# Ending every block without GpSimd's DMA drain, and loading two tiles of head 1 in the attention stage

## The chip, the cores and the metric

The kernel runs on the 8 cores of one Trainium2 chip, one launch, no communication between cores: each core computes half of the 1024 rows of one of the 4 batches. The metric is the device time of the slowest core in microseconds (us). Engines: PE (TensorE), DVE (VectorE), ACT (ScalarE), POOL (GpSimd), SP (SyncE, which only issues transfers here).

## The reference, cut to what matters

```
x = x + xattn(layernorm(x), ctx, ctx)      # 16 heads of 64; 1024 queries, 1601 keys; biases on q, k, v and out
    a = softmax(q k^T / 8);  o = a v;  o @ Wo + bo
x = x + ffn(layernorm(x))                  # gate, up (512 -> 1408), silu(gate) * up, down
    every linear quantises x and w to FP4 in blocks of 16 along the contracted dimension
```

All products keep float32 accuracy: an operand is split into a high and a low part, and three (or, in attention, arranged) products of the parts are summed.

## The kernel before, in words

Four stages, each a block with its own instruction stream for each engine: `project`, `attend`, `project_out`, `ffn`. At a block's end every engine drains and meets the others in a barrier: each adds to a gather semaphore, POOL waits for all of them and then releases them. POOL's own drain stands ahead of its wait.

`project` makes keys, values and queries of all heads and stores their parts to DRAM (`k_parts`, `v_parts`, `q_parts`), through a ring of four `front.stage` buffers: ACT and DVE fill one, SP stores it, and ACT waits for a store to land before it fills that buffer again. The last eight of these blocks are the queries (here q0 to q7, lines L588, L690 and the store L398). Between them PE already does the row maxima of head 0 and the first five of head 1 (`unit_product`, L230), so that `attend` can begin with scores at once. For that, head 0's tiles and some of head 1's are read back from DRAM within `project`. The tiles of head 0 and head 1 lie in `front_arena`, those of the third ring place (`att_key_a`, `att_val`, ...) in memory of `attend`; head h uses ring place h mod 3.

A head needs: `key_b` and `query_c` for its row maxima (semaphore `kc_loaded`); `key_a`, `query_a`, `query_b` for its scores (`kq_loaded`); `val` for weighing (`v_loaded`); and its row maxima, placed as two rows of `query_b` by two small transfers from `front_nmax_rows` (`place_max`, L224, semaphores `first_placed` for head 0 and `max_placed` after). For head 0 POOL issues these two at the end of `project`, for the later heads SP does in `attend`.

In `attend` the work of PE is a fixed list over 16 x 13 tiles (head, block of 128 keys). Tile e's turn is: one item of the next head's maxima, scores of tile e+2 (two products, L905 and L906), weighing of tile e (L916, L926). So scores of tile 13, the first of head 1, stand in the turn of tile 11. Before them PE waits:

```
if t == 0:
    pe.wait_ge(kq_loaded[par], key_a_queries(h))
    pe.wait_ge(*front.placed(h))
```

SP has one list for all its transfers of `attend`. Before: it waits until all stores of `project` have landed, loads all of head 2 (`load(2)`, `load_val(2)`), the bias `bv`, and then waits for the maxima of head 1 and places them; from there on, for each head, loads of the head two further on and then the maxima of the next.

Of the kernel before, what the change touches and what calls it, by code (L numbers as in the profile page):

```python
# [25 lines left out]
HEADS, DH = 16, 64  # L26
# [221 lines left out]
def project(nc, x, ctx_t, wq, bq, wk, bk, wv, mask, gu, down, q_parts, k_parts, v_parts, packed, front, ident):  # L248
# [13 lines left out]
    queries = [(j, mb, 0) for j in (4, 5) for mb in range(MB)]  # L262
# [46 lines left out]
    with ExitStack() as ctx:  # L309
# [31 lines left out]
        turned, t_hi, t_lo = m.sem("turned"), m.sem("t_hi"), m.sem("t_lo")  # L341
        a_loaded = [m.sem(f"a_loaded{i}") for i in range(A_RING)]
        quant_step, snapped, packed_done = m.sem("quant_step"), m.sem("snapped"), m.sem("packed_done")
        block = ctx.enter_context(nc.Block())

        def ctx_cols(c):

# [3 lines left out]
        @block.sync  # L351
        def _(sp):
            def load_w(j):
                _, src, half = HALVES[j]
                sp.wait_ge(w_lo, DK * j)
                sp.dma_start(wraw[:], src.rearrange("(k p) n -> p k n", p=P)[:, :, half * HALF:(half + 1) * HALF]
                             ).then_inc(w_loaded, 16)

            def load_ctx(c):
                k0, n = ctx_cols(c)  # L360
                if c >= 2:
                    sp.wait_ge(ctx_lo, DK * (c - 1))
                sp.dma_start(raw[:, c % 2, :, 0:n], ctx_t.rearrange("(k p) n -> p k n", p=P)[:, :, k0:k0 + n]
                             ).then_inc(ctx_loaded[c % 2], 16)

            def landed(before):

                for i in range(ST):
                    sp.wait_ge(stored[i], 16 * len(range(i, before, ST)))

            def copy_queries(o):
                st = stage[number[o] % ST][:].bitcast(F32)
                sp.dma_start(first.query_c[0:DH, :].bitcast(F32), st[0:DH, 0:SEQ]).then_inc(front.first_query, 16)
                for par in range(2):
                    tiles, rows = front.head(par), slice(par * DH, (par + 1) * DH)
                    if par == 1:
                        sp.dma_start(tiles.query_c[0:DH, :].bitcast(F32), st[rows, 0:SEQ]).then_inc(front.queried, 16)
                    for half in range(2):
                        sp.dma_start(tiles.query_a[half * DH:(half + 1) * DH, :].bitcast(F32), st[rows, 0:SEQ]
                                     ).then_inc(front.queried, 16)  # L380
                    sp.dma_start(tiles.query_b[0:DH, :].bitcast(F32), st[rows, BANK:BANK + SEQ]
                                 ).then_inc(front.queried, 16)

            def store(o):
                j, i, c = outs[o]
                kind, _, half = HALVES[j]
                sp.wait_ge(o_lo, o + 1)
                if o == first_out[4]:
                    copy_queries(o)
                st = stage[number[o] % ST][:].bitcast(F32)  # L390
                if kind == "v":
                    dst, src = v_parts[half, i], st
                else:
                    k0, n = KC[c] if kind == "k" else (0, SEQ)
                    rows = (k_parts if kind == "k" else q_parts).rearrange("s (m p) n -> m p s n", p=P)
                    dst = rows[half * MB + i, :, :, k0:k0 + n]
                    src = st.rearrange("p (s n) -> p s n", s=2)[:, :, 0:n]
                sp.dma_start(dst, src).then_inc(stored[number[o] % ST], 16)  # L398

            _, src, half = HALVES[0]  # L400
            for k in range(DK):
                rows = slice(k * P, (k + 1) * P)
                sp.dma_start(wraw[:, k, :], src[rows, half * HALF:(half + 1) * HALF]).then_inc(first_w[k], 16)
                sp.dma_start(raw[:, 0, k, 0:KC[0][1]], ctx_t[rows, 0:KC[0][1]]).then_inc(first_ctx[k], 16)
            load_ctx(1)
            for n, src in (("k", bk), ("q", bq)):
                sp.dma_start(bias[n][:], src.rearrange("(m p) -> p m", p=P), allow_slow_non_contiguous=True
                             ).then_inc(b_loaded, 16)
            load_ctx(2)
            load_w(1)  # L410
            sp.dma_start(front.mask_raw[Front.MASK_ROW:Front.MASK_ROW + 1, :], mask).then_inc(front.mask_loaded, 16)
            load_ctx(3)
            for o in range(NO):
                if o in number:
                    store(o)
                if o == first_out[4] - 1:

                    sp.wait_ge(made, first_out[4])
                    landed(first_out[3])
                    front.load_key_b(sp, 0, first, k_parts, 0)  # L420
                if o == first_out[4]:
                    front.load_key_a(sp, 0, first, k_parts, 0)
                    front.load_val(sp, 0, first, v_parts, 0)
                    front.load_key_b(sp, 1, front.head(1), k_parts, 1)
                if outs[o] == queries[4]:
                    front.load_key_a(sp, 1, front.head(1), k_parts, 1)
                if outs[o] == queries[6]:
                    front.load_val(sp, 1, front.head(1), v_parts, 1)
                if o == first_out[1]:

                    sp.wait_ge(ctx_lo, DK * len(KC))
                    sp.dma_start(xraw, x.rearrange("(t p) n -> p t n", p=P)).then_inc(x_loaded, 16)
                for what, j in beside[o]:
                    if what == "w" and j + 1 < len(HALVES):
                        load_w(j + 1)
# [286 lines left out]
def attend(nc, q_parts, k_parts, v_parts, bv, wo, o_all, wo_raw, front, ident):  # L722
# [43 lines left out]
    with ExitStack() as ctx:  # L766
# [27 lines left out]
        o_copied, l_copied, inv_made, o_biased = (  # L794
            m.sem(n) for n in ("o_copied", "l_copied", "inv_made", "o_biased"))
        bv_loaded, wo_loaded = m.sem("bv_loaded"), m.sem("wo_loaded")
        block = ctx.enter_context(nc.Block())

        def use_of(what, head):

# [14 lines left out]
        def _(pool):  # L815
# [18 lines left out]
            for h in range(HEADS):  # L834
                for t in range(1, pooled(h)):
# [12 lines left out]
                    if h > 0 and t == OUT_AT + 3:  # L848
                        add_bias(h - 1)
            add_bias(HEADS - 1)  # L850

        @block.sync
        def _(sp):
            def load(h):
                par, feats = h % HEAD_RING, slice(h * DH, (h + 1) * DH)
                tiles = heads[par]
                front.load_key_b(sp, par, tiles, k_parts, h)
                sp.dma_start(tiles.query_c[0:DH, :].bitcast(F32), q_parts[0, feats, :]).then_inc(kc_loaded[par], 16)
                front.load_key_a(sp, par, tiles, k_parts, h)
                for half in range(2):  # L860
                    sp.dma_start(tiles.query_a[half * DH:(half + 1) * DH, :].bitcast(F32), q_parts[0, feats, :]
                                 ).then_inc(kq_loaded[par], 16)
                sp.dma_start(tiles.query_b[0:DH, :].bitcast(F32), q_parts[1, feats, :]).then_inc(kq_loaded[par], 16)

            def load_val(h):
                front.load_val(sp, h % HEAD_RING, heads[h % HEAD_RING], v_parts, h)

            def place_max(h):

                sp.wait_ge(c_freed, use_of("turn_max", h) + 1)  # L870
                front.place_max(sp, h % HEAD_RING, heads[h % HEAD_RING], nmax_rows[h % 2], max_placed[h % HEAD_RING])

            for i in range(Front.STAGES):
                sp.wait_ge(front.stored[i], 16 * len(range(i, Front.BLOCKS, Front.STAGES)))
            for h in range(1, HEADS):
                ahead = h + HEAD_RING - 2
                if ahead < HEADS:
                    if ahead >= HEAD_RING:

                        sp.wait_ge(scored, (ahead - HEAD_RING + 1) * KT)  # L880
                    load(ahead)
                    if ahead >= HEAD_RING:
                        sp.wait_ge(lo_weighed, (ahead - HEAD_RING + 1) * KT)
                    load_val(ahead)
                if h == 1:
                    sp.dma_start(bv_all, bv.rearrange("(o n) -> o n", o=1).to_broadcast([P, FEATS])
                                 ).then_inc(bv_loaded, 16)
                place_max(h)

            sp.dma_start(wo_raw[:], wo.rearrange("(k p) n -> p k n", p=P)).then_inc(wo_loaded, 16)  # L890
            sp.wait_ge(wo_loaded, 16)
# [271 lines left out]
def project_out(nc, o_all, wo_raw, x, bo, packed, gate_up, down, x1, xt, first, ident):  # L1163
# [19 lines left out]
    with ExitStack() as ctx:  # L1183
# [20 lines left out]
        pool_round, down_lo = m.sem("pool_round"), m.sem("down_lo")  # L1204
        quantised = [m.sem(f"quantised{t}") for t in range(XT)]
        quant = Quantiser(m, nc, DIM, quant_step, 2)
        block = ctx.enter_context(nc.Block())

        def use_of(kind, i):
            return uses.index((kind, i))  # L1210
# [20 lines left out]
        def _(pool):  # L1231
# [29 lines left out]
            turner.scale(pool, 9, items[9])  # L1261
            for n in (7, 8, 9):
                low_of_down(n)

        @block.tensor
        def _(pe):
# [123 lines left out]
def ffn(nc, packed, gate_up, down, x1, xt, out, first, ident):  # L1390
# [40 lines left out]
    with ExitStack() as ctx:  # L1431
# [11 lines left out]
        turned, t_hi, t_lo = turner.turned, turner.hi, turner.lo  # L1443
        quant_step, snap_step, h_ready, down_made, y_ready, stored = (
            m.sem(n) for n in ("quant_step", "snap_step", "h_ready", "down_made", "y_ready", "stored"))
        block = ctx.enter_context(nc.Block())
        QS = 7

        def wide(s):
# [235 lines left out]
```

## Time and profile before

| what | us |
|---|---|
| median of 3 runs (691.17 to 692.2) | 691.66 |
| the profiled execution's own time | 692.63 |
| span of its slowest core (core 2), first to last instruction | 690.8 |
| the other cores' spans | 683.7 to 689.6 |
| end of `project`'s last product to first score of `attend`, core 2 | 209.79 to 215.74 |
| first score of head 1, core 2 | 233.92 |

PE is busy 91% of the span, and in the attention stage without a pause. The time outside the span (1.8 us) is what the execution takes beyond the first and last instruction. All times in rows count from the first instruction of that core.

### The profile page before, as it was taken

How to read it: one execution, taken by the hardware profiler on the slowest of the kernel's cores; microseconds unless marked ns; L12 is line 12 of the kernel's file. 1: busy time of each engine (PE TensorE's matmuls, PEld its weight loads, DVE VectorE, ACT ScalarE, POOL GpSimd, SP SyncE). 2: the span in 40 equal slices, each digit the busy share in tenths (PEclk: the TensorE clock that was granted, in tenths of full speed). 3: DMA queues.
4: the chain of work that ended last, by engine and by line, in shares of the span. 5: the costliest groups of instructions: out<-in, count | busy, mean ns of one | idle time of the engine just before them, and what ended most of it. 6: DMA issues, size and time to landing. Idle time of an engine off the chain costs nothing. (4 is left out here: it accounts for less than half of the span.)

```text
span 690.8 us, 9738 instructions; the slowest of 8 cores (683.7 to 690.8 us)
## 1 busy us (share of the span) xinstructions
PE 630.7 (91%) x3151; PEld 521.0 (75%) x3151; DVE 548.8 (79%) x1007; ACT 348.2 (50%) x636; POOL 450.9 (65%) x394
## 2 busy tenths in 40 slices
PE   4989899879886999999999999999998975899997
PEld 4889788667764777777777777777767864799996
DVE  3399599998865988888888899888746889867675
ACT  4343223232314877777778788777875241222221
POOL 2028486585945987787777787777855565865752
PEclk9999999999998999999999999999998997999999
DMA  7979868679898956566666655654212000000001
GB/s 165 327 255 234 306 223 281 229 237 322 225 250 219 217 126 137 129 131 151 152 152 152 140 124 131 135 131 103 66 58 77 1 0 1 0 1 1 2 1 61
DMA packets 63461, 97.62 MB, mean 141 GB/s; under 512 B 6065, under 2 KB 43058, under 8 KB 63410
## 3 DMA queue, kind: packets, MB, share of 16 engines
q1 hardware_dynamic: 61122, 88.34, 47.8%
q0 software_dynamic: 2288, 8.66, 4.4%
q8 instruction: 25, 0.41, 0.3%
q14 instruction: 26, 0.21, 0.1%
HBM read 63.87 MB, written 32.00 MB: 139 GB/s over the span
## 5 line engine op out<-in xcount | busy, mean ns | idle before, releaser
L846 POOL TENSOR_TENSOR att_acc<-att_acc,att_p_hi 128x512 f32<-128x512 f32 x157 | 202.2, 1288 | 36.6 <-ACT att_p_hi L988 17.8
L988 ACT ACTIVATE att_p_hi<-att_s_bank 128x512 fp32r<-128x512 f32 x208 | 124.9, 601 | 63.0 <-PE att_s_bank L906 57.7
L1021 DVE TENSOR_TENSOR att_p_lo<-att_s_bank,att_p_hi 128x512 fp32r<-128x512 f32 x208 | 140.0, 673 | 13.2 <-ACT att_s_bank L990 12.2
L990 ACT ACTIVATE att_s_bank<-att_s_bank 128x512 f32<-128x512 f32 x208 | 124.8, 600 | 0.0
L240 DVE TENSOR_REDUCE front_pmax<-att_c_bank 128x1 f32<-128x512 f32 x175 | 117.4, 671 | 5.7 <-PE att_c_bank L230 5.7
L465 POOL TENSOR_TENSOR proj_a<-proj_a,proj_magic 128x1024 f32<-128x1024 f32 (+1 forms) x19 | 40.0, 2103 | 67.3 <-DVE proj_magic L657 67.1
L525 PE MATMUL proj_obank<-proj_w_hi,front_arena 128*128 128x512 f32 x208 | 69.0, 409 | 2.1 <-DVE front_stage L688 2.1
L525 PE MATMUL proj_obank<-front_arena,proj_w_hi 128*128 128x384 f32 (+2 forms) x224 | 60.9, 354 | 6.9 <-DVE front_stage L690 6.9
L905 PE MATMUL att_s_bank<-front_arena 128*128 128x512 f32 x143 | 60.2, 421 | 6.2 <-PEq L309 5.9
L906 PE MATMUL att_s_bank<-front_arena 128*128 128x512 f32 x143 | 57.2, 400 | 0.0
L916 PE MATMUL att_o_bank<-att_p_hi,front_arena 128*128 128x512 f32 x143 | 56.8, 398 | 0.0
L926 PE MATMUL att_l_bank<-att_p_lo,front_arena 128*66 128x512 f32 x143 | 54.7, 394 | 0.0
L230 PE MATMUL att_c_bank<-front_arena 128*128 128x512 f32 x115 | 47.1, 411 | 3.5 <-DVE front_nmax_rows L1035 3.3
L525 PEld LDWEIGHTS proj_obank<-proj_w_hi,front_arena 128*128 128x128 f32 x208 | 40.6, 195 | 12.4 <-DVE front_stage L688 2.6
L525 PEld LDWEIGHTS proj_obank<-front_arena,proj_w_hi 128*128 128x128 f32 x224 | 42.8, 198 | 8.4 <-DVE front_arena L611 4.0
L525 PE MATMUL proj_obank<-proj_w_lo,front_arena 128*128 128x512 f32 x104 | 42.3, 407 | 0.0
L588 ACT ACTIVATE front_stage<-proj_obank,proj_bk 128x384 fp32r<-128x384 f32 (+2 forms) x32 | 18.8, 594 | 46.2 <-DMA dram_k_parts<-front_stage 41.1
L525 PE MATMUL proj_obank<-front_arena,proj_w_lo 128*128 128x384 f32 (+2 forms) x112 | 39.3, 351 | 0.0
L905 PEld LDWEIGHTS att_s_bank<-front_arena 128*128 128x128 f32 x143 | 27.4, 192 | 15.7 <-issue 7.3
L586 ACT ACTIVATE front_stage<-proj_obank 128x512 fp32r<-128x512 f32 x26 | 15.1, 597 | 47.6 <-DMA dram_v_parts<-front_stage 30.9
L1471 POOL TENSOR_TENSOR kept_hidden<-kept_hidden,ffn_magic 128x384 f32<-128x384 f32 (+1 forms) x16 | 15.0, 940 | 34.6 <-DVE ffn_magic L1603 34.6
L230 PEld LDWEIGHTS att_c_bank<-front_arena 128*128 128x128 f32 x115 | 22.1, 192 | 18.2 <-DVE front_nmax_rows L1035 7.6
(234 smaller groups left out, 1607.3 us busy)
## 6 DMA issues: line engine op xcount, KB each, us to landing
dram_v_parts<-front_stage SPq DMA_DIRECT2D x26, 512.0 KB, 4.2
front_arena<-dram_k_parts SPq DMA_DIRECT2D x33, 400.5 KB, 6.6
front_arena<-dram_v_parts SPq DMA_DIRECT2D x11, 832.0 KB, 9.4
dram_k_parts<-front_stage SPq DMA_DIRECT2D x16, 384.0 KB, 4.2
proj_a<-in_w_gate_up POOLq DMA_DIRECT2D x11, 512.0 KB, 6.6
front_arena<-dram_q_parts SPq DMA_DIRECT2D x36, 128.0 KB, 7.3
att_val<-dram_v_parts SPq DMA_DIRECT2D x5, 832.0 KB, 8.9
dram_q_parts<-front_stage SPq DMA_DIRECT2D x8, 512.0 KB, 10.4
```

The costliest lines, as they stand in the source:

```text
L230: return nc.tensor.matmul(bank[:], tiles.query_c[:, qt * P:(qt + 1) * P], tiles.key_b[:, c * self.WIDE:(c + 1) * self.WIDE], start=True, s ...
L240: return self.nc.vector.tensor_reduce(self.pmax[h % 2][:, qt, c:c + 1], bank[:], AX.X, ALU.max)
L465: nc.gpsimd.tensor_tensor(slot, slot, mag, ALU.add).then_inc(snapped, 1)
L525: last = nc.tensor.matmul(bank[:, 0:n], lhs, rhs, start=(k == 0 and s == v == 0), stop=(k == DK - 1 and s == 1))
L846: nc.gpsimd.tensor_tensor(acc[h % 2][:], acc[h % 2][:], p_hi[e % HI_RING][:].bitcast(F32), ALU.add).then_inc(summed, 1)
L905: nc.tensor.matmul(bank[:], tiles.key_a[:, keys], tiles.query_a[:], start=True, stop=False)
L906: nc.tensor.matmul(bank[:], tiles.key_b[:, keys], tiles.query_b[:], start=False, stop=True).then_inc(scored, 1)
L916: nc.tensor.matmul(o_bank[h % O_RING][:], heads[h % HEAD_RING].val[:, t, 0:2 * DH], p_hi[e % HI_RING][:], start=(t == 0), stop=(t == KT - ...
L926: nc.tensor.matmul(l_bank[0:ROW, :], heads[h % HEAD_RING].val[:, t, DH:DH + ROW], p_lo[e % LO_RING][:], start=(t == 0), stop=(t == KT - 1) ...
L988: nc.scalar.activation(p_hi[e % HI_RING][:], s_bank[e % S_RING][:], ACT.Exp, scale=DH ** -0.5).then_inc(hi_made, 1)
L990: nc.scalar.activation(s_bank[e % S_RING][:], s_bank[e % S_RING][:], ACT.Exp, scale=DH ** -0.5).then_inc(exped, 1)
L1021: nc.vector.tensor_tensor(p_lo[e % LO_RING][:], s_bank[e % S_RING][:], p_hi[e % HI_RING][:].bitcast(F32), ALU.subtract).then_inc(lo_made, 1)
```

## The change

The first pair of lines of the diff stands in all four stages. Three things change. First, all four blocks are opened with `no_gpsimd_drain=True`: POOL's drain at a block's end is not there any more, POOL goes straight to its wait in the barrier, and the other engines drain and then add to the gather semaphore in an instruction of its own. In two places POOL now waits for its own last operations by a semaphore instead. Second, `key_a` of head 1 (two transfers of 400.5 KB) and `val` of head 1 (832 KB) are no longer issued between the query stores of `project`, but in `attend`, behind `key_b` and `query_c` of head 2. Third, the wait for the stores of `project` stands behind `key_b` of head 2 and ahead of `query_c` instead of ahead of everything.

```diff
-        block = ctx.enter_context(nc.Block())
+        block = ctx.enter_context(nc.Block(no_gpsimd_drain=True))
...
-                if outs[o] == queries[4]:
-                    front.load_key_a(sp, 1, front.head(1), k_parts, 1)
-                if outs[o] == queries[6]:
-                    front.load_val(sp, 1, front.head(1), v_parts, 1)
...
             add_bias(HEADS - 1)
+            pool.wait_ge(o_biased, HEADS)
...
                 front.load_key_b(sp, par, tiles, k_parts, h)
+                if h == 2:
+                    for i in range(Front.STAGES):
+                        sp.wait_ge(front.stored[i], 16 * len(range(i, Front.BLOCKS, Front.STAGES)))
                 sp.dma_start(tiles.query_c[0:DH, :].bitcast(F32), q_parts[0, feats, :]).then_inc(kc_loaded[par], 16)
+                if h == 2:
+                    front.load_key_a(sp, 1, heads[1], k_parts, 1)
+                    load_val(1)
                 front.load_key_a(sp, par, tiles, k_parts, h)
...
-            for i in range(Front.STAGES):
-                sp.wait_ge(front.stored[i], 16 * len(range(i, Front.BLOCKS, Front.STAGES)))
...
                 low_of_down(n)
+            pool.wait_ge(down_lo, 4)
```

How the change moves SP's list: these are its rows from the reading back of head 0 to the placing of head 1's maxima, in the kernel before. `front_arena<-dram_k_parts ... x2` is a `key_a`, the same without x2 a `key_b`, `front_arena<-dram_v_parts` a `val`; `dram_q_parts<-front_stage` is a query store.

```order
L201 DMA front_arena<-dram_k_parts 64x1602
L398 DMA dram_q_parts<-front_stage 128x2x512 [waits proj_o_lo] x4
L207 DMA front_arena<-dram_k_parts 64x1602 x2
L398 DMA dram_q_parts<-front_stage 128x2x512 [waits proj_o_lo] x2
L213 DMA front_arena<-dram_v_parts 128x13x128
L398 DMA dram_q_parts<-front_stage 128x2x512 [waits proj_o_lo]
L309 UNCONDITIONAL_BRANCH
L852 UNCONDITIONAL_BRANCH [waits barrier_Pool_Activation_PE_DVE_SP_release]
L201 DMA att_key_b<-dram_k_parts 64x1602 [waits front_stored2,front_stored3,front_stored1,front_stored0]
L858 DMA att_query_c<-dram_q_parts 64x512
L207 DMA att_key_a<-dram_k_parts 64x1602 x2
```

Behind these come `query_a` (two), `query_b`, `val` of head 2, `bv`, and the two transfers that place head 1's maxima. And the changed kernel, the same stretch through to these two:

```order
L398 DMA dram_q_parts<-front_stage 128x2x512 [waits proj_o_lo] x7
L309 UNCONDITIONAL_BRANCH
L849 UNCONDITIONAL_BRANCH [waits barrier_Pool_Activation_PE_DVE_SP_release]
L201 DMA att_key_b<-dram_k_parts 64x1602
L858 DMA att_query_c<-dram_q_parts 64x512 [waits front_stored2,front_stored3,front_stored1,front_stored0]
L207 DMA front_arena<-dram_k_parts 64x1602 x2
L213 DMA front_arena<-dram_v_parts 128x13x128
L207 DMA att_key_a<-dram_k_parts 64x1602 x2
L864 DMA att_query_a<-dram_q_parts 64x512 x2
L866 DMA att_query_b<-dram_q_parts 64x512
L213 DMA att_val<-dram_v_parts 128x13x128
L887 DMA front_stage<-in_bv 128x1024
```

Three transfers left the row of query stores and stand now ahead of eight others, and all of them ahead of the two that place head 1's maxima (L224, waiting for `att_c_freed`). On POOL, at the end of the attention stage, the last two biases (`kept_o_all`) were followed by the barrier:

```order
L842 TENSOR_TENSOR att_acc<-att_p_hi 128x512 [waits att_c_filled,att_hi_made]
L846 TENSOR_TENSOR att_acc<-att_acc,att_p_hi 128x512 [waits att_summed,att_hi_made] x7
L831 TENSOR_TENSOR kept_o_all<-kept_o_all,front_stage 128x4x64 [waits att_c_freed] x2
L766 UNCONDITIONAL_BRANCH
L1230 UNCONDITIONAL_BRANCH [waits barrier_Pool_Activation_PE_DVE_SP_gather]
```

In the changed kernel a wait for these two stands there (the drain, which only waits, is not listed in either):

```order
L838 TENSOR_TENSOR att_acc<-att_p_hi 128x512 [waits att_c_filled,att_hi_made]
L842 TENSOR_TENSOR att_acc<-att_acc,att_p_hi 128x512 [waits att_summed,att_hi_made] x7
L827 TENSOR_TENSOR kept_o_all<-kept_o_all,front_stage 128x4x64 [waits att_c_freed] x2
L762 UNCONDITIONAL_BRANCH [waits att_o_biased]
L1231 UNCONDITIONAL_BRANCH [waits barrier_Pool_Activation_PE_DVE_SP_gather]
```

Nothing else moved: PE, DVE and ACT have the same work in the same order.

## Rows read from the trace of the kernel before

**Rows 1.** Two cores: span, mean granted share of TensorE's clock.
```profile
core 2: 690.8 us, clock 0.965
...
core 4: 688.6 us, clock 0.968
```

**Rows 2.** Timeline of core 2's PE (start us, us): stage's start, head 1's first score.
```profile
209.40 0.40 PE L525 MATMUL proj_obank<-proj_xt_hi,proj_w_lo 128*128 128x512 f32 x1
215.74 0.77 PE L905 MATMUL att_s_bank<-front_arena 128*128 128x512 f32 x1 [5.94 <-PEq L309]
...
233.92 0.44 PE L905 MATMUL att_s_bank<-front_arena 128*128 128x512 f32 x1
```

**Rows 3.** First barrier (L309), core 2: duration ns, start us.
```profile
L309 POOLq DRAIN  x1: 7874/7874/7874, 207.4 to 207.4; - x1
...
L309 SPq DRAIN  x1: 128/128/128, 213.0 to 213.0; - x1
```

**Rows 4.** POOL's transfers of head 0's maxima (L224), core 2.
```profile
L224 POOL DMA_DIRECT2D front_arena<-front_nmax_rows x2: 529/536/544, 207.0 to 207.5; - x2
...
DMA to landing us min/median/max: 5.9/6.4/6.9
```

**Rows 5.** SP of core 2, timeline: start us, issue us, transfer.
```profile
211.33 1.60 SPq L398 DMA_DIRECT2D dram_q_parts<-front_stage  x1
218.53 0.45 SPq L201 DMA_DIRECT2D att_key_b<-dram_k_parts  x1
...
224.42 3.56 SPq L886 DMA_DIRECT2D front_stage<-in_bv  x1
228.93 1.34 SPq L224 DMA_DIRECT2D front_arena<-front_nmax_rows  x2
```

**Rows 6.** Loads of core 2 from 218.5 on: KB each, us to landing.
```profile
att_val<-dram_v_parts SPq DMA_DIRECT2D x1, 832.0 KB, 8.8
att_key_a<-dram_k_parts SPq DMA_DIRECT2D x2, 400.5 KB, 7.3
...
front_stage<-in_bv SPq DMA_DIRECT2D x1, 512.0 KB, 9.4
```

**Rows 7.** PE of core 4 at the two places of rows 2.
```profile
215.34 0.77 PE L905 MATMUL att_s_bank<-front_arena 128*128 128x512 f32 x1 [2.50 <-PEq L309]
...
233.60 0.48 PE L905 MATMUL att_s_bank<-front_arena 128*128 128x512 f32 x1 [0.35 <-DMA front_arena<-front_nmax_rows]
```

**Rows 8.** Stretches, core 2: five engines' us, PEclk, DMA share, GB/s.
```profile
219.50:233.00 13.50, 13.15 (x54) 9.41 (x54) 12.98 (x24) 10.07 (x20) 12.35 (x11) 0.94 0.99 233
222.00:224.00 2.00, 2.00 (x9) 1.59 (x10) 2.00 (x4) 1.40 (x3) 1.83 (x2) 1.00 0.99 181
228.00:230.00 2.00, 2.00 (x10) 1.24 (x9) 1.97 (x5) 1.47 (x4) 1.86 (x2) 1.00 1.18 250
230.00:232.00 2.00, 2.00 (x10) 1.60 (x9) 2.00 (x5) 1.92 (x4) 1.79 (x2) 1.00 1.16 330
```

**Rows 9.** SP of core 4, as rows 5.
```profile
214.37 0.36 SPq L398 DMA_DIRECT2D dram_q_parts<-front_stage  x1
217.55 0.45 SPq L201 DMA_DIRECT2D att_key_b<-dram_k_parts  x1
```

**Rows 10.** Core 4's store of 214.37: KB, us to landing.
```profile
dram_q_parts<-front_stage SPq DMA_DIRECT2D x1, 512.0 KB, 3.1
```

**Rows 11.** A wait of core 4's PE in project: total us, times, longest.
```profile
PE proj_obank L505 <- DVE front_nmax L245: 4.0, 1, 4.0
```

**Rows 12.** Core 4 after that wait, core 2 after its pause (as rows 8).
```profile
205.90:212.80 6.90, 6.90 (x18) 5.05 (x18) 4.06 (x8) 0.00 (x0) 1.07 (x2) 0.58 1.02 321
...
215.70:221.20 5.50, 5.46 (x13) 4.23 (x14) 2.54 (x5) 4.30 (x7) 5.11 (x12) 0.50 0.40 108
```

**Rows 13.** POOL's drain at the second barrier (L766), core 2.
```profile
L766 POOLq DRAIN  x1: 830/830/830, 520.1 to 520.1; - x1
```

More of the change, by code:

```diff
@@ L796, in attend @@
         bv_loaded, wo_loaded = m.sem("bv_loaded"), m.sem("wo_loaded")
-        block = ctx.enter_context(nc.Block())
+        block = ctx.enter_context(nc.Block(no_gpsimd_drain=True))
         def use_of(what, head):
@@ L1206, in project_out @@
         quant = Quantiser(m, nc, DIM, quant_step, 2)
-        block = ctx.enter_context(nc.Block())
+        block = ctx.enter_context(nc.Block(no_gpsimd_drain=True))
         def use_of(kind, i):
@@ L1445, in ffn @@
             m.sem(n) for n in ("quant_step", "snap_step", "h_ready", "down_made", "y_ready", "stored"))
-        block = ctx.enter_context(nc.Block())
+        block = ctx.enter_context(nc.Block(no_gpsimd_drain=True))
         QS = 7
```

## The prediction

> **What bounds the kernel now.** The cores come first [rows 1]: the slowest sets the time, and the spread among them is 7 us, so a term that is good for one core and bad for another is counted on both. I take core 2, the slowest, and core 4, for which the change's place looks different. By the page PE is the busiest engine, 91% of the span, and a timeline of PE shows no pause in the attention stage after its start. So what PE loses or gains there goes into the time in full.
>
> PE's longest pause in all is at the border of `project` and `attend`: on core 2 the last product ends at 209.8 and the first score starts at 215.74, 5.94 us later [rows 2]. The barrier's instructions tell who was last [rows 3]: POOL's drain began at 207.43 and took 7.87 us, to 215.30, while SP, next to last, was through at 213.11. The drain waits for POOL's own two transfers, the maxima of head 0, which landed only 5.9 and 6.9 us after their issue, at 212.9 and 214.4 [rows 4]. They shared the DMA engines with `key_a` and `val` of head 1 and the query stores.
>
> The second thing to see is what stands at the first score of head 1, tile 13. On core 2 it starts at 233.92 [rows 2]. SP began its list at 218.53, when the last query store had landed, and the two transfers of head 1's maxima were issued at 228.93 behind all of head 2 and `bv` [rows 5]. `bv`, issued at 224.42, landed 9.4 us later, at 233.8 [rows 5, 6]. On core 4 the same score is marked as having waited 0.35 us for exactly these two transfers [rows 7]. So they land when the queue ahead of them has been worked off, 4 us after their issue, and PE needs them just then: there is no slack. And the DMA engines were full all that time, a share of 0.99 from 219.5 to 233 at 233 GB/s [rows 8]: SP's list is bound by transfer, not by issue.
>
> **The change, part by part.**
>
> *The drain, and the border.* On core 2 the border then ends with SP: its last store is issued at 211.33. It took 1.60 us there, with a full queue [rows 5], and 0.36 on core 4 [rows 9]; I take 0.36, since two loads are gone from the queue. With 0.13 of SP's drain [rows 3] that is 211.9. From the drain's end at 215.30 to the first score it was 0.44 us, so the score starts at 212.3, 3.4 us earlier. The maxima of head 0 have to be there by then, 4.8 us after the second's issue at 207.5; without 1.6 MB beside them I take that as done, else up to 2 us come back. On core 4 the pause is only 2.50 us [rows 7] and SP's store comes at 214.37 [rows 9]: nothing to gain. The bounds of this part are 0 and 3.4 us. PE's end in `project` I leave where it is: the stores for which ACT and PE wait there were issued before `key_a` of head 1. A gain of up to 0.5 us is possible.
>
> *The other three barriers.* POOL's drain at the end of `attend` lasted 0.83 us, from 520.08 [rows 13], but the last bias runs in it, and the semaphore wait that replaces it ends with the same operation. I count 0, within 0.1 us each way; the rest have POOL done long before.
>
> *SP's list in `attend`.* Everything but head 2's `key_b` now starts when the last store has landed: 211.33 + 3.1 (a landing behind a short queue, [rows 10]) = 214.45 on core 2, 4.1 earlier than 218.53; on core 4 the 3.1 us are its own, so 217.55 stays. Ahead of head 1's maxima there are now `key_a` and `val` of head 1 besides, 801 + 832 KB [rows 6], and `key_b` of head 2, 400.5 KB, has gone ahead in the time of waiting. Net 1232.5 KB, 1.26 MB, more on a queue that was full. At the fastest stretch, 330 GB/s, that is 3.8 us, at the slowest, 181, 7.0, at the mean, 233, 5.4 [rows 8]. Two thirds are `val`, which ran in the stretches at 250 to 330 (0.85 MB, 2.6 to 3.4 us), the rest keys at 181 to 233 (0.41 MB, 1.8 to 2.3): I take 5.0. The Trainium skill, DMA: Bandwidth & Descriptors, "Where 436 GB/s comes from", puts HBM's limit for a core at about 358 GB/s; by it the term would be 3.5 us (an estimate from that page), and core 2's sum 1.5 us smaller. The trace has no stretch here above 330, so the row decides.
>
> *The first score of head 1.* Before, it came 15.4 us after the list's start on core 2 (233.92 - 218.53) and 16.05 on core 4 (233.60 - 217.55). Now: core 2 at 214.45 + 15.4 + 5.0 = 234.9, 1.0 later than before; core 4 at 217.55 + 16.05 + 5.0 = 238.6, 5.0 later. PE would have been ready at 212.3 + 18.2 (before, 233.92 - 215.74) = 230.5 on core 2, or up to 2.7 earlier if its clock is whole at the start. So PE waits 4.4 to 7.1 us, and behind this wait, in PE's order, stands everything else of the tile and of all later ones; ACT, DVE and POOL wait for PE. `key_a` and `val` of head 1 themselves come soon enough: they are first in the list, 1.7 MB that is in by about 223, and are wanted at 230.
>
> *The clock.* After a pause of 5.94 us PE ran at the half clock, 0.50 for 5.5 us, and after one of 4.0 us core 4 had 0.58 over 6.9 us [rows 11, 12]. Half a clock for 5.5 us is 2.75 us of work lost. The new pause is as long; I add 2.5 us (bounds 0 and 3.4). What is saved at the stage's start by a shorter pause does not count, because PE waits at tile 13 anyway.
>
> *Sum.* Core 2: 690.8 + 1.0 + 2.5 = 694.3. Core 4: 688.6 + 5.0 + 2.5 = 696.1. Which core has the worst border changes from one execution to another, so I take the middle, 695.2, for the slowest span; 4.4 more than 690.8. The profiled execution took 692.63, of which 1.8 lie outside the span, and the median shown is 691.66, 1.0 below it. Against the median: 691.66 + 4.4 = **696.0 us**, 0.6% slower.
>
> **The rivals.**
>
> *Faster: the maxima of head 1 are not held up.* The price that decides is the net term. On core 4 the score comes later by that term alone (without the clock), so 688.6 + 2.2 reaches the old 690.8: it has to be below 2.2 us, 1.26 MB at 570 GB/s, which no row comes near. The other way is that the two small transfers overtake: each has only four rows of 512 bytes. The Trainium skill, DMA: Bandwidth & Descriptors, "Queues, rings and completion order", says that completion is not first in, first out for one issuing engine, and that a transfer may use few of the 16 rings. The wait on core 4, 4 us after the issue [rows 7], speaks against it here. If it did hold, core 2 would keep its 3.4 us, core 4 nothing, and the slowest span would be about core 4's 688.6, 2.2 less: 689.5.
>
> *About the same: same wait, cheaper.* The net term is 3.8 or a little less, the clock does not fall, PE is done earlier in `project`: core 4 at 688.6 + 3.8 - 0.5 = 691.9, core 2 below, so 1.1 more: 692.8; with a half of the clock's cost 694.
>
> *Dearer.* The term is 7.0 and the clock costs 3.4: core 4 at 699.0, 8.2 more, 699.9. For it speaks that `val` of head 0 and other mixed loads share the memory of all cores; against it, that the stretch at 181 was short.
>
> **How the numbers follow.** Chances: the forecast with a wait and a slow clock, 692.9 to 699.5: 0.70; the cheap wait, 690.3 to 693.8: 0.16, three quarters of it within 0.2% (1.4 us, about what a measurement of this kernel tells from no change); faster, about 689.5: 0.09; dearer: 0.05. Slower is then 0.70 + 0.04 + 0.05 = 0.79, the same 0.12, faster 0.09. A range from 691 to 699.5 leaves out the faster case, the dearer one and a little of the cheap one; the forecast's own part of it begins at 692.9.
>
> **What would show it.** In the changed profile: no drain of POOL at L309 and a first score 3.4 us earlier on cores like 2 (border); the list's second transfer 3.1 us after the last store's issue (start); PE's wait for `front_arena<-front_nmax_rows` at the first score of head 1, 4 us or more, as the one new row among its waits (queue); 15.4 + 5 us from the list's second transfer to that score (net term); a granted clock of 0.5 behind it (clock); all later heads at their old pace. If that wait is missing or under 2 us, the prediction is wrong, and the gain at the border shows.

## The result and the profile after

The changed kernel takes 696.75 us in the median of 4 runs (696.26 to 697.89), the kernel before 691.41 in the median of its 4: a ratio of 1.0082, 95% interval 1.0061 to 1.0104, so by the ratio about 5.7 us slower (the two medians lie 5.3 apart). All ratios and spans below are over executions in which no die was disturbed. The profiled execution took 696.99 us. Its cores, first the slowest and then the two of [rows 1] (span, mean granted clock):

```profile
core 0: 695.2 us, clock 0.962
...
core 2: 692.4 us, clock 0.966
...
core 4: 693.6 us, clock 0.947
```

PE of core 2 at the places of [rows 2] (start us, duration us, in brackets the idle time before and what ended it): the last product of `project`, the first score of `attend`, and the first score of head 1 behind the product ahead of it.

```profile
207.76 0.39 PE L521 MATMUL proj_obank<-proj_xt_hi,proj_w_lo 128*128 128x512 f32 x1
210.72 0.47 PE L906 MATMUL att_s_bank<-front_arena 128*128 128x512 f32 x1 [2.57 <-PEq L309]
...
227.85 0.39 PE L230 MATMUL att_c_bank<-att_key_b,att_query_c 128*128 128x512 f32 x1
234.66 0.77 PE L906 MATMUL att_s_bank<-front_arena 128*128 128x512 f32 x1 [6.42 <-DMA front_arena<-front_nmax_rows]
```

And of core 4, as [rows 7]:

```profile
211.00 0.77 PE L906 MATMUL att_s_bank<-front_arena 128*128 128x512 f32 x1 [2.57 <-PEq L309]
...
236.29 0.77 PE L906 MATMUL att_s_bank<-front_arena 128*128 128x512 f32 x1 [7.30 <-DMA front_arena<-front_nmax_rows]
```

The pause at the border is now 2.57 us on both cores, where it was 5.94 and 2.50. Then comes a wait that was not there: 6.42 and 7.30 us ahead of head 1's first score, for the two small transfers that place its maxima. On the eight cores it is 5.81 to 7.71 us, 6.67 in the mean; before, no core had more than 0.35. On core 2 the drains of the first barrier (L309; duration ns, start us) answer [rows 3]. POOL has none, and SP's comes last:

```profile
L309 ACTq DRAIN  x1: 717/717/717, 208.2 to 208.2; - x1
L309 DVEq DRAIN  x1: 789/789/789, 208.9 to 208.9; - x1
L309 SPq DRAIN  x1: 130/130/130, 210.1 to 210.1; - x1
```

SP's list on core 2, to be read beside [rows 5] (start us, us of issuing, transfer):

```profile
209.69 0.36 SPq L398 DMA_DIRECT2D dram_q_parts<-front_stage  x1
210.54 0.45 SPq L201 DMA_DIRECT2D att_key_b<-dram_k_parts  x1
212.84 0.45 SPq L858 DMA_DIRECT2D att_query_c<-dram_q_parts  x1
213.34 1.23 SPq L207 DMA_DIRECT2D front_arena<-dram_k_parts  x2
214.61 0.59 SPq L213 DMA_DIRECT2D front_arena<-dram_v_parts  x1
...
223.22 7.78 SPq L887 DMA_DIRECT2D front_stage<-in_bv  x1
231.04 1.34 SPq L224 DMA_DIRECT2D front_arena<-front_nmax_rows  x2
```

The list's second transfer follows the last store by 3.15 us. The load of `bv` blocks SP for 7.78 us, where it was 3.56, and only then can the maxima be asked for: 20.3 us after the first score of `attend`. Before, SP was through with `bv` at 227.98 and stood until 228.93 [rows 5], 13.2 us after the first score, for the maxima to be made. The same loads' times to landing (KB each, us) were 7.3 for `key_a` of head 2 and 9.4 for `bv` in [rows 6]:

```profile
att_key_a<-dram_k_parts SPq DMA_DIRECT2D x2, 400.5 KB, 11.4
...
front_stage<-in_bv SPq DMA_DIRECT2D x1, 512.0 KB, 15.4
```

Three stretches of core 2 in the columns of [rows 8] (five engines' busy us, granted clock, DMA share, GB/s): behind the wait, from the list's second transfer on, and the 3 us ahead of the last store.

```profile
234.66:240.16 5.50, 5.50 (x13) 4.03 (x14) 1.72 (x3) 2.17 (x4) 1.28 (x1) 0.50 1.04 230
212.84:228.34 15.50, 13.81 (x58) 9.26 (x56) 15.33 (x28) 12.56 (x25) 14.21 (x15) 1.00 0.94 208
206.69:209.69 3.00, 1.46 (x7) 0.87 (x5) 1.82 (x3) 0.69 (x1) 0.00 (x0) 1.00 0.02 2
```

PE is busy through the first of them, but at half the clock. The third holds a thing that was not foreseen: at the end of `project`, where the two loads used to run, the transfer engines now do nothing.

### The profile page after: what moved, and what is told of

Its sections match the earlier page's. It is cut to its first block and busy times, and to the rows that moved or that the text cites. A ratio compares the mean times of both kernels' runs of the same rounds, so it can differ in the third digit from the quotient of the medians.

```text
span 695.2 us, 9752 instructions; the slowest of 8 cores (687.8 to 695.2 us)
## 1 busy us (share of the span) xinstructions
PE 632.7 (91%) x3151; PEld 522.2 (75%) x3151; DVE 551.5 (79%) x1007; ACT 348.4 (50%) x636; POOL 451.5 (65%) x394
## 5 line engine op out<-in xcount | busy, mean ns | idle before, releaser
L521 PEld LDWEIGHTS proj_obank<-proj_w_hi,front_arena 128*128 128x128 f32 x208 | 40.9, 197 | 13.2 <-DVE front_stage L684 3.2
L582 ACT ACTIVATE front_stage<-proj_obank 128x512 fp32r<-128x512 f32 x26 | 15.4, 597 | 50.9 <-DMA dram_v_parts<-front_stage 34.2
L838 POOL TENSOR_TENSOR att_acc<-att_p_hi 128x512 f32<-128x512 f32 x16 | 20.7, 1295 | 28.1 <-issue 20.7
## 6 DMA issues: line engine op xcount, KB each, us to landing
front_arena<-dram_k_parts SPq DMA_DIRECT2D x33, 400.5 KB, 6.5
```

What stands on the lines that cost most here:

```text
L521: last = nc.tensor.matmul(bank[:, 0:n], lhs, rhs, start=(k == 0 and s == v == 0), stop=(k == DK - 1 and s == 1))
```

## The experiments

All runs in one table. The border and the wait at tile 13 are from the profiled execution: mean over the eight cores, and the wait's range. Spans are means over the executions compared: of all cores, and of the slowest. The kernel before has a border of 5.22 us and, on the chips used, mean spans of 685.9 to 686.4 and 689.6 to 690.3 for the slowest core.

| kernel | border | wait (range) | all cores | slowest | ratio to before (95%) |
|---|---|---|---|---|---|
| changed | 2.55 | 6.67 (5.81 to 7.71) | 691.9 | 695.1 | 1.0082 (1.0061 to 1.0104) |
| changed, again (e11) | 2.55 | 7.23 (6.57 to 8.39) | 692.0 | 696.1 | 1.0069 (1.0035 to 1.0103) |
| drains alone (e1) | 4.02 | 1.28 (0.58 to 3.16) | 686.6 | 692.2 | 1.0036 (1.0007 to 1.0065) |
| loads alone (e2) | 2.48 | 7.54 (5.32 to 10.3) | - | - | - |
| loads alone (e10) | 2.48 | 7.01 (6.12 to 8.05) | 692.0 | 696.9 | 1.0097 (1.0073 to 1.0122) |
| `bv` behind (e3) | 2.54 | 4.57 (3.56 to 6.07) | 689.1 | 693.9 | 1.0057 (1.0036 to 1.0078) |
| maxima early (e4) | 2.55 | 0 | 684.2 | 688.7 | 0.9992 (0.9967 to 1.0016) |
| maxima in the middle (e5) | 2.55 | 0.22 (0 to 0.87) | 683.7 | 688.6 | 0.9979 (0.9963 to 0.9995) |
| only `key_a` moved (e6) | 4.21 | 0.85 (0.08 to 1.66) | 685.8 | 689.9 | 0.9996 (0.9973 to 1.0020) |
| drains alone, `bv` behind (e7) | 4.10 | 0.17 (0 to 1.22) | 685.2 | 688.4 | 0.9973 (0.9959 to 0.9988) |
| only `val` moved (e8) | 2.82 | 3.77 (0.29 to 8.01) | 687.9 | 695.4 | 1.0075 (1.0047 to 1.0103) |
| `val` moved, `key_a` late (e9) | 2.66 | 4.25 (1.47 to 8.93) | 689.3 | 695.3 | 1.0076 (1.0055 to 1.0096) |
| e6 and 832 KB more (e12) | 4.55 | 5.13 (2.97 to 7.57) | 691.5 | 694.8 | 1.0072 (1.0043 to 1.0102) |

### Each part alone: e1, e2, e10

e1 is the kernel before with the new ends of blocks and the two semaphore waits of POOL, and nothing else:

```diff
-        block = ctx.enter_context(nc.Block())
+        block = ctx.enter_context(nc.Block(no_gpsimd_drain=True))
```

> Only the drain is left out; the two loads of head 1 stay between the query stores. Theory (head 1's maxima queue behind the loads of the attention stage): the border of the stages shortens by at most about 1 us, because the maxima of head 0 still land late beside those loads, and the first score of head 1 stays where it was, since SP's list starts with the last store's landing as before: 691.4 us, within 1 us, no change. Rival (the drain's removal is a gain of its own, taken away later by something else): 688.5. Rival (the barrier in its new form costs): above 693.

Measured: 693.67 us against 691.0, a ratio of 1.0036. Two rows of core 2's PE, the first score of `attend` and that of head 1, and the clock behind the latter:

```profile
213.51 0.48 PE L906 MATMUL att_s_bank<-front_arena 128*128 128x512 f32 x1 [3.50 <-DMA front_arena<-front_nmax_rows]
...
234.50 0.65 PE L906 MATMUL att_s_bank<-front_arena 128*128 128x512 f32 x1 [3.16 <-DMA front_arena<-front_nmax_rows]
```
```profile
234.60:238.00 3.40, 3.40 (x9) 2.43 (x10) 1.10 (x2) 1.33 (x3) 0.00 (x0) 0.50 0.99 218
```

The drain was not the last cause of the pause. With it gone, the first score waits for the maxima of head 0 themselves, and 1.2 us of 5.22 are won in the mean. That gain is used up at tile 13, where the maxima of head 1 still come when the queue ahead of them is through. On core 2 the second wait also brings 3.4 us at half the clock. So the theory had the border, but not the first score of head 1, which it left unmoved, nor the time: 693.67 is where the rival of a dearer barrier put it. That the barrier is not the cause, e7 below shows.

e2 is the changed kernel with the drains put back (the diff above reversed), run again as e10. The later wait for the stores, behind `key_b` of head 2, stays in it; no run takes that part by itself.

> Only the loads move; all blocks keep GpSimd's drain. Theory: as the whole change, 696.5 us within 1 us, PE waiting 6 to 7 us for head 1's maxima; the drain is short (under 4 us instead of 7.9), because the maxima of head 0 land sooner. Rival (the loss comes from the missing drain): 691.4.

> The loads moved, the blocks ended with the drain as before, measured once more. Theory (the loads alone make the loss; the drain is short once no store of POOL's is late): wait 7 to 7.9 us and 696.5 to 699 us, not faster than the changed kernel. Rival (the two parts of the change only cost together): 692 us or less.

e2 has a single execution to compare (699.01 us), so its time says little; its wait, 7.54 us, spoke for the loads already. e10 settles it: 698.94 us, a ratio of 1.0097. The drains of POOL and SP and the first score, core 0:

```profile
L309 POOLq DRAIN  x1: 3366/3366/3366, 201.9 to 201.9; - x1
...
L309 SPq DRAIN  x1: 122/122/122, 206.5 to 206.5; - x1
```
```profile
207.10 0.64 PE L906 MATMUL att_s_bank<-front_arena 128*128 128x512 f32 x1 [2.52 <-PEq L309]
```

So the drain takes 3.4 us, not 7.9, once the loads are out of the way of POOL's two transfers; it ends ahead of SP's and costs nothing. The border is as short with the drains as without them (2.48 and 2.55 us), and the mean span of the cores is 692.0 in both. Moving the loads, with the wait for the stores, makes both the short border and the loss.

### Less ahead of the maxima: e3, e4, e5, e7

e3 issues the load of `bv` behind the maxima:

```diff
                 if h == 1:
+                    place_max(h)
                     sp.dma_start(bv_all, ...).then_inc(bv_loaded, 16)
-                place_max(h)
```

> The whole change, with the load of bv (512 KB) behind the placing of head 1's maxima instead of ahead of it. Theory: that much less in the queue, 1.3 to 2.3 us at 400 to 230 GB/s, comes off PE's wait in full: 695.0 us, wait 4.5 to 5.5 us. Rival (PE waits for key_a or val of head 1, or all transfers are slow): 696.7, no change.

Measured: the wait falls by 2.1 us to 4.57, the ratio to 1.0057. For the wait that is the 512 KB taken out, as expected. The time, 696.11 us, is above the 695.0 expected, and the interval overlaps the changed kernel's, so the time alone does not tell the theory from its rival.

e4 places the maxima right behind `key_a` and `val` of head 1, ahead of the rest of head 2:

```diff
                     load_val(1)
+                    place_max(1)
                 front.load_key_a(sp, par, tiles, k_parts, h)
...
-                place_max(h)
+                if h > 1:
+                    place_max(h)
```

> The whole change, with the placing of head 1's maxima in SP's list right behind key_a and val of head 1, ahead of the rest of head 2 and bv. Theory: the wait at head 1's first score is gone, the gain at the border stays, about 3 us under the kernel before: 688.5 us (687 to 690). Rival (key_a and val of head 1 are late themselves): PE waits for them at tile 13, 693 or more.

Measured: 690.34 us, a ratio of 0.9992. No core waits at tile 13, but 688.5 was expected, and the interval includes no change. SP of core 4:

```profile
216.56 0.75 SPq L213 DMA_DIRECT2D front_arena<-dram_v_parts  x1
225.14 1.33 SPq L224 DMA_DIRECT2D front_arena<-front_nmax_rows  x2
226.51 1.28 SPq L207 DMA_DIRECT2D att_key_a<-dram_k_parts  x2
```

SP has to wait until 225.14 for the maxima to be made, so 8 us pass in which it issues nothing, and all later loads are late. The four even-numbered cores then wait 1.0 to 1.5 us for `query_c` of head 3, the other four 0.5 to 0.7 us for the maxima of head 2; core 4 by this row (waits of PE: total us, times, longest):

```profile
PE att_c_bank L230 <- DMA front_arena<-dram_q_parts: 1.2, 1, 1.2
```

e5 puts the two transfers behind `key_a` of head 2 instead, so that this time is used.

> The changed kernel with head 1's maxima requested behind key_a and values of head 1 and key_a of head 2, ahead of the rest of head 2 and the biases. Theory (the first score of head 1 waits because the maxima land behind everything that stands ahead of them in the transfer queue): the maxima land about 16 us after the first score of attend, TensorE asks for them after 17.5 us, so no wait at tile 13; the later wait of 1.2 to 1.5 us for head 3's query_c, that stood behind the very early maxima, is gone or under 0.5 us; about 688.5 us, 2.5 under the kernel before. Rival (the time that a wait gives back is set elsewhere, by the biases or by head 3's loads, and not by the maxima): a wait of over 1 us stays somewhere before tile 30 of the stage, and the time is 690 to 691.5 us.

Measured: 690.14 us, a ratio of 0.9979 (0.9963 to 0.9995). The waits are nearly as the theory says: at tile 13 at most 0.04 us on six cores and 0.82 and 0.87 on two, and none of PE's pauses from there to 270 us is above 0.37. The time is 1.8 us below before and not 2.5, which lies in the rival's range, though its wait of over 1 us is not there. The cores' mean span fell by 2.2 us, the slowest core's by 1.5.

e7 takes e1 and moves `bv` behind the maxima, as in e3.

> The kernel before with the blocks ended without GpSimd's drain and with the biases' load behind the maxima of head 1; all loads of head 1 stay in project. Theory (the 1.2 us that the ends of blocks gave back at the border were turned into a wait for the maxima, because the queue behind the border is as long as before): with about 2 us less in the queue ahead of the maxima that wait of 0.6 to 3.2 us is gone, and the time is about 690 us, 1 under the kernel before. Rival (ending without the drain costs time by itself, or later waits give the gain back): 692.5 to 693.5 us, as with the drains alone taken out.

Measured: 690.24 us, a ratio of 0.9973 (0.9959 to 0.9988). The wait is gone on six cores (1.22 us at most), and the border's gain stays. So the drain's removal costs nothing by itself; e1 lost because the gain met a full queue.

### Which of the two loads: e6, e8, e9, e12

e6 leaves `val` of head 1 in `project` and moves `key_a` alone:

```diff
+                if outs[o] == queries[6]:
+                    front.load_val(sp, 1, front.head(1), v_parts, 1)
...
-                    load_val(1)
```

> The changed kernel with the values of head 1 loaded in project, as before; only key_a of head 1 is moved. Theory (the wait is the queue's length): the wait at head 1's first score falls from 6.7 us by the 3 to 3.8 us of the values' transfers, to about 3 us, and the time to 693 to 694.5 us. Rival (the wait is the landing of small transfers as such, or the order, and not the KB ahead of them): the wait stays at 6 to 7 us and the time at 696.7 us.

Measured: 691.06 us, a ratio of 0.9996, a wait of 0.85 us. Half of the KB cost nothing; about 3 us of wait and 693 to 694.5 us were expected. To see where these KB went, stretches of 3 us of core 4 in the columns of [rows 8], from 3 us ahead of the last store on: e1 (nothing moved), e6, and the changed kernel.

```profile
207.56:210.56 3.00, 1.46 (x7) 0.86 (x5) 2.10 (x4) 0.69 (x1) 0.00 (x0) 1.00 1.01 329
...
213.56:216.56 3.00, 3.00 (x9) 2.18 (x8) 1.44 (x3) 2.81 (x6) 2.85 (x5) 0.61 0.57 189
216.56:219.56 3.00, 2.31 (x10) 1.55 (x9) 3.00 (x6) 1.66 (x4) 2.79 (x4) 1.00 0.39 93
```
```profile
201.39:204.39 3.00, 1.46 (x7) 0.87 (x5) 1.82 (x3) 0.69 (x1) 0.00 (x0) 1.00 0.89 213
204.39:207.39 3.00, 0.72 (x2) 0.65 (x3) 0.00 (x0) 1.28 (x1) 1.91 (x9) 0.68 0.96 289
207.39:210.39 3.00, 3.00 (x9) 2.16 (x7) 1.29 (x2) 2.44 (x5) 2.85 (x5) 0.50 0.68 132
```
```profile
206.97:209.97 3.00, 1.46 (x5) 0.83 (x4) 0.75 (x1) 0.69 (x1) 0.00 (x0) 0.91 0.00 0
209.97:212.97 3.00, 1.97 (x5) 1.62 (x6) 0.00 (x0) 2.02 (x3) 1.90 (x9) 0.66 0.61 183
212.97:215.97 3.00, 3.00 (x11) 2.03 (x9) 2.37 (x4) 2.64 (x6) 2.85 (x5) 0.77 0.80 170
```

With both loads in `project` the engines are full up to the border and then have a hole of 6 us at shares of 0.57 and 0.39: SP's list may not start before the last store has landed, and that store lies behind the loads. With one load moved the store lands sooner (3.7 us after its issue against 6.0, means), and the hole shrinks to 3 us at 0.68. e6 also has the later wait for the stores, so that `key_b` of head 2 is under way in that hole; what this does by itself no run tells. With both moved there is a new hole of 3 us at 0.00 ahead of the border. From this came a theory, that idle time is what costs and either load could fill it; e8 and e9 tested it. e8 keeps `key_a` in `project` and moves `val`; e9 has the same with `key_a` at the place that `val` had (`queries[6]` in place of `queries[4]`).

```diff
+                if outs[o] == queries[4]:
+                    front.load_key_a(sp, 1, front.head(1), k_parts, 1)
...
-                    front.load_key_a(sp, 1, heads[1], k_parts, 1)
```

> The changed kernel with key_a of head 1 loaded in project at its old place; only the values of head 1 are moved. Theory (what costs is the time in which the transfer engines stand idle at the end of project once the loads are gone: 3 to 4.6 us; one of the two loads, whichever, fills most of it): the wait at head 1's first score is 1 to 2.5 us, against 6.7 us with both moved and 0.85 us with the values kept, and the time 691 to 692.5 us. Rival (the values' transfers are dearer behind the border than key_a's, as the step from both moved to key_a moved alone suggests): the wait stays at 4.5 to 6 us and the time at about 695 us.

> As the run before, with key_a loaded in project one step later, at the place that the values had; the values are moved. Theory (idle time at the end of project): the load fills the last microseconds as the values did, the DMA share of the 3 us ahead of the last store is 0.75 or more, the wait 0.5 to 1.5 us and the time about 691 us. Rival (the values are the dear ones): the wait stays at 4.5 to 6 us and the time at about 695 us.

> The changed kernel once more, as the yardstick of the three runs beside it: a wait of 5.8 to 7.7 us at head 1's first score, a DMA share near 0 in the 3 us ahead of the last store of project, and 696 to 698 us by the theory; by the rival (the first comparison was chance) within 0.2% of the kernel before.

Measured: 696.46 and 697.03 us, as slow as the changed kernel beside them (e11: 697.65, within the 696 to 698 expected). By the time the rival has it, by the trace neither. The mean wait lies between both (3.77 and 4.25 us), and the cores fall apart. Core 0 and core 1 of e8:

```profile
235.00 0.77 PE L907 MATMUL att_s_bank<-front_arena 128*128 128x512 f32 x1 [6.44 <-DMA front_arena<-front_nmax_rows]
...
225.34 0.47 PE L907 MATMUL att_s_bank<-front_arena 128*128 128x512 f32 x1 [1.31 <-DMA front_arena<-front_nmax_rows]
```

In both kernels, in all four pairs of neighbours (0 and 1, 2 and 3, ...), the core that comes to the border later, counted from its own first instruction, waits longer: in e8 6.44, 5.41, 4.57 and 8.01 us against 1.31, 0.29, 0.50 and 3.63. Of the last pair, core 7 and core 6 over 16 us from the list's second transfer on:

```profile
213.03:229.00 15.97, 15.15 (x62) 10.35 (x60) 15.33 (x28) 12.80 (x25) 14.53 (x16) 0.96 0.91 181
...
209.58:225.50 15.92, 13.95 (x58) 9.39 (x58) 15.61 (x29) 12.97 (x25) 14.48 (x16) 1.00 0.95 233
```

The same list moves at 181 GB/s on one and at 233 on the other. That two neighbours stand in each other's way is not shown. By the raw times in the trace, which seem to be on one clock for the two cores of a pair, core 6 began 6.4 ms after core 7, so these two did not run side by side at all; in e8 and e9 the core that waits longer is in all eight pairs the one that began first, by 15 us to 6.4 ms. What ran beside it no run here tells. A full end of `project` is not enough, either: e9 has a DMA share of 0.92 in the last 3 us on core 2, and that core waits 7.03 us all the same. The theory that idle time ahead of the border is the whole cost has fallen.

e12 asks whether `val` is dear by itself. It is e6 with two loads of 416 KB more behind the moved `key_a`, into free stage buffers; nothing reads them.

```diff
+        extra = m.sem("extra")
...
                     front.load_key_a(sp, 1, heads[1], k_parts, 1)
+                    for i in range(2):
+                        sp.dma_start(front.stage[i][:, 0:832].bitcast(F32), k_parts[i, 0:P, 0:832]).then_inc(extra, 16)
...
+            sp.wait_ge(extra, 32)
```

> The kernel that moves only key_a of head 1 (values kept in project), with 832 KB more in the attention stage behind that key_a: two loads of 416 KB in rows of 3328 bytes that nothing reads. The KB ahead of head 1's maxima are then the changed kernel's, without the values' transfer. Theory by the bytes (about 4 us for 832 KB behind the border, whatever they are): the wait at head 1's first score goes from 0.85 us to 4 to 5 us, the mean span of the cores up by 4 to 5 us, and the time to 694 to 696 us. Rival (it is the values' transfer, in rows of 512 bytes, that is dear): the wait stays at 2 us or less and the time under 692.5 us.

Measured: 696.66 us against 690.74, just above the 694 to 696 expected, a wait of 5.13 us, 4.3 more than e6, and a mean span 5.7 us above e6's. The end of `project` is as full as in e6, and core 4 waits all the same:

```profile
204.10:207.10 3.00, 1.46 (x7) 0.87 (x5) 1.82 (x3) 0.69 (x1) 0.00 (x0) 1.00 0.85 202
```
```profile
236.04 0.77 PE L911 MATMUL att_s_bank<-front_arena 128*128 128x512 f32 x1 [7.57 <-DMA front_arena<-front_nmax_rows]
```

So on top of the moved `key_a` it is KB, whatever they are: 832 KB in other rows cost 4.3 us of wait and 5.7 of mean span, `val` 5.8 and 6.1 (from e6 to the changed kernel). The 801 KB of `key_a` alone were free. That a hole behind the border takes them fits the stretches above but is not shown by itself; besides, the maxima can't be asked for earlier than they are made, 13.2 us after the first score on core 0 in e1 and e6 alike. What comes on top is paid in full. What stays open is why `val` alone (e8) parts the neighbours and `key_a` alone (e6), with about as many KB, does not. No run here tells that.

## Why the prediction came out, step by step

**The border: right in size on core 2, wrong about its owner.** The pause there fell by 3.37 us (3.4 predicted), and on core 4 nothing was gained. That the size came out is luck: the step gave the gain to the drain's removal and asked of the loads only that the maxima of head 0 be there in time. e10 has the drains and the same border of 2.48 us; e1 has them removed and keeps 4.02. What was late was POOL's pair of small transfers, and the loads that left `project` had delayed them.

**PE's end in `project`: left where it was, and 2.2 us earlier in this profile** (mean of the cores, 208.4 to 206.2). e1 and e7, with all loads in `project`, end it at 206.75 and 206.5, so this is hardly an effect of the moved loads; the profile of before had ended late, as far as one profile of each kernel tells. The single cores moved more: core 4 by 4.4 us, which is why its first score of head 1 came at 236.29 and not at 238.6. Core 2 had 234.66 for 234.9.

**The other barriers: nothing, as predicted.** From head 1's first score to the end e10 takes 457.74 us and e11 457.70 (means of the cores).

**SP's list: its start right, the net term mis-sized.** The start is 3.15 us after the last store, for 3.1. From there to the score it took 21.8 us on core 2 (15.4 + 6.4) and 23.2 on core 4 (16.05 + 7.1), where 5.0 had been added: the term is 6.4 to 7.1 us, at and just over its upper bound of 7.0. Put down to the added 1.26 MB alone, that is some 178 to 197 GB/s and not the 250 that the choice of 5.0 implies. The choice weighed `val` by the fast stretches of [rows 8], and those were the wrong rows. The Trainium skill's figure for HBM's limit (DMA: Bandwidth & Descriptors, "Where 436 GB/s comes from"), about 358 GB/s for a core, would have made it 3.5 us; the measurement lies farther from it than from the rows. The step also took the price as even over the KB. By e6, e8 and e12 it is not: the first of the two loads costs the cores' mean span nothing (e6) or 1.5 us (e8), the second some 4 to 6 us more; and the slowest core pays in e8 as much as with both moved.

**The wait: right in size, but the step missed where most of it is lost.** 4.4 to 7.1 us were predicted for core 2, where 6.42 came; on all cores it is 5.81 to 7.71, the only new wait of PE above 1.2 us. (Without any pause PE was not before either: on core 2 it waits 0.4 us once a head for DVE, 4.7 us in all before and 4.8 after.) The prediction held SP's list to be bound by transfer, not by issue. But the issue itself is held up: over the cores SP asks for the maxima 16.3 to 21.1 us after the first score of `attend`, against 12.8 to 13.6 before, 5.1 us later in the mean.

The faster rival rested on small transfers overtaking. In part they do: on core 2 the score starts at 234.66, while `bv`, issued ahead of the maxima, is in at 238.6 (223.22 + 15.4), and on six of the eight cores the maxima are there before `bv`, by 0.1 to 4.2 us. So the trace agrees with the Trainium skill's rule that completion is not first in, first out (DMA: Bandwidth & Descriptors, "Queues, rings and completion order"). It did not save the wait, because a transfer that is not yet issued can overtake nothing, and because behind a full queue the maxima still take their time: those of core 0 land 2.5 us after the second one's issue ends and those of core 3 6.1 us after; in e4, with 8 us of quiet ahead of them, 1.0 us on both. e3, e4, e5 and e7 show the same from the other side: with less ahead of the maxima, the wait shrinks or goes.

**The clock: right.** On each core the granted clock falls to 0.50, the lower of its two levels (1.2 of 2.4 GHz), during the wait and stays there for 6.8 to 10.2 us, and from the score to the end the cores take 2.9 us longer in the mean (455.5 to 458.4), 2.2 in e10 and e11; 2.5 were added.

**The sum.** +4.4 was predicted and +5.7 measured (4.2 to 7.2 by the interval); the control e11 gives +4.8. A net term 1.4 to 2.1 us too small met a `project` that ended earlier, and the two errors hide each other in the profile: that core 2's score came within 0.3 us of its forecast is luck.

## What to carry to other kernels

Before moving loads across a barrier, look for the holes in the transfer engines' share on both sides: KB that fall into a hole may be free (e6, but not e8), those behind a full one cost their whole time at the slow stretches' rate. When a small transfer is what an engine waits for, look at when it can be issued as well as at when it lands, for a large load ahead of it in the list can hold up the issue: placing the maxima ahead of five loads (e5) turned a loss of 0.7 to 0.8% into a gain of 0.2%, without touching what had been moved. And a drain that ends last may only be the messenger; ask what it waits for, since removing it shows the next wait.

## What was not expected of the hardware

POOL's drain at the first barrier took 7.9 us with the loads beside it [rows 3] and 3.2 to 3.4 us without them (e10, cores 5 and 0). Transfers of 2 KB landed 1.0 us after their issue ended in a quiet moment (e4, cores 0 and 3) and up to 6.1 us after it behind loads (core 3 of the changed kernel), and on core 2 they were in 3.9 us ahead of a load of 512 KB issued before them. A load of 512 KB held SP in its issue for 3.56 us before and 7.78 after (core 2). Two neighbouring cores moved the same list at 181 and 233 GB/s (e8, cores 7 and 6). Behind a wait of 3.16 us the granted clock was 0.50 (e1, core 2); behind waits of 0.1 to 1.7 us (e6) it stayed whole.
